# Moving the lower-half subtraction of the first experts' hidden layer from VectorE to GpSimd

**Trace summary.** How to read it: one execution, slowest core, us unless ns; L and a number is a source line. 1 busy time by engine, 2 the same in 40 slices (tenths; PEclk the granted TensorE clock), 3 DMA queues, 4 the chain that set the end, 5 groups by cost and what they waited for, 6 DMA issues and landing times.

```text
span 677.4 us, 18094 instructions
## 1 busy us (share of the span) xinstructions
PE 547.4 (81%) x6562; PEld 490.0 (72%) x6562; DVE 535.0 (79%) x1111; ACT 377.5 (56%) x604; POOL 375.3 (55%) x317
## 2 busy tenths in 40 slices
PE   5799999999997733799861765159999999999991
PEld 5698898989896632677741544149999999999981
DVE  3669899999999669699985898648788877888761
ACT  1566586877775351799862677305444554444531
POOL 8047688898889422766307783041455545455332
PEclk9899999999999776799995579669999999999997
DMA  8400112121212242799744532542455445545422
GB/s 299 133 1 2 63 41 80 40 80 41 78 41 79 72 111 106 224 298 272 227 155 128 164 110 66 145 83 52 73 76 79 79 79 72 73 80 80 63 25 23
DMA packets 58997, 67.63 MB, mean 100 GB/s; under 512 B 29025, under 2 KB 49250, under 8 KB 58658
## 3 DMA queue, kind: packets, MB, share of 16 engines
q1 hardware_dynamic: 48018, 46.91, 23.5%
q0 software_dynamic: 10896, 19.58, 15.8%
HBM read 44.83 MB, written 16.53 MB: 91 GB/s over the span
## 4 chain that ended last, share of the span: by engine, by line
PE 47%; DVE 23%; ACT 9%; issue 9%; DMA 6%; POOL 5%; DVEq 0%; POOLq 0%; SPq 0%; ACTq 0%
PE banks L1383 44%; POOL rv L554 2%; DMA out<-slot_region,lg 2%; DMA wb_region<-sorted_y,slots 2%; DVE w_region L1006 2%; DVE heads L998 1%; ACT slot_region L808 1%; PE banks L1599 1%; DVE heads L981 1%; DVE w_region L1011 1%; DVE w_region L988 1%; ACT w_region L815 1%; DMA wb_region<-wk 1%; POOL wb_region L632 1%; DVE x_res L1016 1%
## 5 line engine op out<-in xcount | busy, mean ns | idle before, releaser
L1383 PE MATMUL banks<-w_region 128*128 128x128 f16 (+6 forms) x1964 | 165.0, 243 | 21.0 <-DVE w_region L1176 8.9
L1383 PEld LDWEIGHTS banks<-w_region 128*128 128x128 f16 (+3 forms) x1964 | 150.6, 118 | 31.0 <-issue 10.0
L1383 PE MATMUL banks<-w_region,wb_region 128*128 (+1 forms) x1000 | 119.4, 277 | 10.5 <-DMA wb_region<-wk 7.1
L645 POOL DMA_INDIRECT out<-slot_region,lg x39 | 63.2, 1622 | 107.8 <-ACT slot_region L855 91.9
L1383 PE MATMUL banks<-slot_region,staging 128*128 128x128 f16 x1872 | 113.3, 222 | 4.0 <-DMA slot_region<-slot_region 4.0
L1383 PEld LDWEIGHTS banks<-w_region,wb_region 128*128 128x128 f16 (+1 forms) x1000 | 100.1, 106 | 21.3 <-issue 11.4
L1383 PEld LDWEIGHTS banks<-slot_region,staging 128*128 128x128 f16 x1872 | 110.2, 99 | 5.6 <-DMA slot_region<-slot_region 4.5
L815 ACT ACTIVATE wb_region<-wb_region 128x1024 f32<-128x1024 f32 x39 | 41.2, 1058 | 127.7 <-DVE wb_region L1225 127.7
L1216 DVE COPY staging<-w_region 128x2048 f16 x78 | 58.3, 750 | 45.4 <-PE banks L1383 44.3
L601 POOL DMA_INDIRECT slot_region<-normed_rows,index x39 | 44.1, 1130 | 42.0 <-DVE index L1191 20.7
L601 POOL DMA_INDIRECT slot_region<-gated_rows,index x39 | 41.8, 1071 | 32.2 <-DVE index L1191 20.6
(11 more groups left out here) (246 smaller groups left out, 1036.7 us busy)
## 6 DMA issues: line engine op xcount, KB each, us to landing
staging<-w_t SPq DMA_DIRECT2D x24, 512.0 KB
sorted_y<-slot_region SPq DMA_DIRECT2D x39, 128.0 KB, 3.9
w_region<-w_t SPq DMA_DIRECT2D x8, 512.0 KB
x_res<-x SPq DMA_DIRECT2D x4, 512.0 KB, 10.5
staging<-w_in SPq DMA_DIRECT2D x4, 512.0 KB
normed_rows<-w_region SPq DMA_DIRECT2D x16, 128.0 KB, 1.7
staging<-w_out SPq DMA_DIRECT2D x4, 512.0 KB
gated_rows<-wb_region SPq DMA_DIRECT2D x16, 128.0 KB, 2.2
```

The source lines that it names most:

```text
L645: g.indirect_dma_start(out=out, out_offset=bass.IndirectOffsetOnAxis(ap=back[:, j:j + 1], axis=0), in_=m.y[:, j % m.YB, 0, :], in_offset=N ...
L1383: return t.matmul(o, a, b, start=start, stop=stop)
```

**Old kernel.**

- median of three runs: 678.98 us
- profiled execution, its own time: 679.61 us
- its span: 677.4 us
- busy: TensorE (matmul): 547.4 us (81%)
- busy: VectorE: 535.0 us (79%)
- busy: ScalarE: 377.5 us (56%)
- busy: GpSimd: 375.3 us (55%)
- lower halves of the first experts (VectorE, L1232), first and last start: 277.9 and 349.5 us
- gathers of the first experts (GpSimd, L601), first and last start: 266.7 and 330.8 us

**Task.**

```python
xd = x2[st]                      # rows sorted by expert
for e in range(E):
    h = h + where(se == e, gelu(xd @ w_in[e] + b_in[e]), 0.0)
for e in range(E):
    y = y + where(se == e, h @ w_out[e] + b_out[e], 0.0)
out = zeros((T, Dm)).at[st].add(y * sp[:, None])
```

**Change tried.** GpSimd makes the lower half of slot j of the first experts, in its loop over slots, behind the gather of slot j + 5. VectorE no longer makes it. The wait for the upper half (`h_hi`) and the signal (`h_lo`) are the same; `m.hl`, `m.g` and `m.hh` keep their two buffers. The second layer's lower halves stay on VectorE.

```diff
@@ -604,6 +604,12 @@
+            def first_lo(j):
+
+                m = moes[0]
+                pool.wait_ge(sem("h_hi"), j + 1)
+                g.tensor_tensor(m.hl[:, j % 2], m.g[:, j % 2], m.hh[:, j % 2], ALU.subtract).then_inc(sem("h_lo"), 1)
+
             def slot_rows(layer):
@@ -618,6 +624,8 @@
                 for j in range(m.NSLOT + 3 * layer):
                     if j + m.AHEAD < m.NSLOT:
                         gather_rows(layer, j + m.AHEAD)
+                    if layer == 0:
+                        first_lo(j)
                     if layer == 1 and j >= 3:
                         scatter_y(j - 3)
@@ -1270,8 +1278,6 @@
                     if 0 <= s - 1 < n:
                         slot_bias(0, s - 1)
-                    if 0 <= s - LAG < n:
-                        slot_lo(0, s - LAG)
```

**Estimate beforehand.** It took GpSimd to bound the first experts' slots at 2.0 to 2.2 us against 1.90: 3 to 10 us lost over 33 slots, some 3 regained, about +5 us in sum, so 684 us, range 678.5 to 693.

**Effect.** Run time went up by 1.9%.

The kernel with the change takes 691.62 us (median of nine runs, 690.09 to 693.75) against 678.16 us for the kernel before, measured beside it: 13.5 us more, ratio 1.0193 with a 95% interval of 1.0174 to 1.0213.

The account below looks back on a forecast made before the run.

Parts of the forecast that it names:

- the pacer of the first experts' slots: First experts' slots: GpSimd replaces VectorE in setting the pace for the 33 slots that still gather, 3 to 10 us lost.
- The length of the subtraction: GpSimd's moved 128x256 subtraction: 0.67 us, from 2.13 us at 1,024 columns and 1.16 at 512.
- GpSimd's time for a slot: First experts' slots: gather, issue, gap and subtraction need 2.0 to 2.2 us of GpSimd, more than the 1.90 before.
- Contention between VectorE and GpSimd unpriced: First experts' slots: the two engines holding each other up was given no size, only named as a risk of slower.
- The other terms: 33 gathering slots lose 0.1 to 0.3 us each, 3 to 10 us; some 3 us return at the end.
- Some 3 us come back at the end: Last five subtractions: no gather lies between them and VectorE has spare time, so some 3 us are regained.
- The later start of gathers is covered: Gathers, each now behind a subtraction on GpSimd, start later but stay some four slots ahead; no cost was added.

**Why the direction was right and the size was not.**

The prediction said that GpSimd, with a gather and a subtraction for each slot in one queue, would become the pacer of the first experts' slots, and forecast about 5 us. GpSimd did become the pacer, and the kernel lost 13.5 us. The main cause is that GpSimd and VectorE hold each other up in SBUF. With the change, the subtraction of GpSimd in about every second slot starts beside VectorE's 128x1024 weight split, which reads two SBUF inputs, and takes 1.65 us where it takes 0.68 alone. Two slots then take 4.83 us where the kernel before took 3.80. When the split read one of its inputs from PSUM (and so left wrong lower halves of those weights), the kernel took 681.8 us and not 691.6; the same exchange on the kernel before moved nothing (ratio 1.0006).

Step by step:

- **The length of the subtraction, estimated at 0.67 us from GpSimd's operations of 1,024 and 512 columns: right.** It is 0.67 to 0.69 us whenever no conflicting VectorE operation is in its way.
- **GpSimd's time for a slot, 2.0 to 2.2 us, from a gather of 0.94 to 1.13, 0.30 of issue and 0.1 of gap: wrong.** Two errors hid each other. The pure work is less than forecast. Between the two operations lie 0.02 us one way and 0.16 the other, not 0.1 and 0.30, and a gather takes 0.97 us: with a subtraction of 0.68, a slot is 1.83 us, below the 1.90 of the kernel before. By its work alone GpSimd would have kept the pace. With contention the slot takes 2.38 us (first to 34th lower half, 275.53 to 353.92 us, 78.4 / 33). So the forecast direction came about by another road than its sum, and is in part luck.
- **"Contention between VectorE and GpSimd unpriced": the step that failed.** It was named and set to zero, and it was the larger part: 9.5 of the 13.5 us came back when the split alone was taken out of it. The profiles had the signs. VectorE was busy for 24.00 of 24 us, so a GpSimd operation had to meet something. And the gathers, 0.94 us at their shortest, mostly took 1.24 to 1.35 beside the splits. With the splits' input in PSUM the gathers' mean fell from 1.15 to 0.98 us. The other terms (3 to 10 us lost, 3 regained) give 0 to 7 us, in the middle 3.5; no term leads to the 5 that was forecast.
- **"Some 3 us come back at the end": wrong.** From the 34th to the last lower half the kernel before took 8.4 us (341.04 to 349.46) and the changed one 8.9 (353.92 to 362.86). In the last four of these slots GpSimd waits 0.5 to 1.6 us for ScalarE's upper half, so it is not GpSimd that sets the pace there, and the splits still ride along.
- **"The later start of gathers is covered": right for the changed kernel as it runs, not for a faster one.** At 4.83 us a pair TensorE's matmuls wait 0.4 us for a gather between 286 and 350 us. At the faster pace of the run with the PSUM input they waited 6.7 us, and the chain of work that ended last lay for 39% of that stretch in the flight of gathers. That run stays 0.5% above the kernel before (interval 0.25 to 0.78%), by 4.0 us. That this is near the forecast 5 us does not confirm the forecast, as GpSimd there waits 6.6 us for its input. These late gathers and VectorE's slower copy (0.59 us for 0.41) are the candidates for the rest. Their shares stay open.

The shift of the last lower half, 13.4 us, splits as follows: 33 slots took 15.3 us more (78.4 against 63.1), the first lower half started 2.4 us earlier, and the end took 0.5 us more.

The Trainium skill, SBUF — State Buffer, "Who interferes with whom", states that a VectorE instruction with two SBUF inputs contends with a GpSimd instruction that reads SBUF, since its second input comes through a read interface that both share, and that one with at most one SBUF input outside the two-port modes does not. The runs agree: the subtraction took 1.65 us beside the split with two SBUF inputs and 0.68 beside the one with a PSUM input, and VectorE's bias operation from PSUM stayed at 0.41 to 0.42 us in the mean in all of them. By that rule the conflict could have been priced from the code: one of VectorE's operations in every second slot is long and has two SBUF inputs.

The same section of the Trainium skill says that issue order decides who blocks. By the start times, the changed kernel's trace agrees: a subtraction that started 0.16 us after the split took 1.65 us and the split 1.28, and one that started 0.04 us before it took 0.69 us and the split 1.74. The run with the split cut into four pieces agrees only in part. The first piece started 0.08 us after a subtraction and took 0.87 us for 0.41. But the last piece started 0.26 us before the next subtraction, during a gather, and was still the one that waited (1.24 us, the subtraction 0.68). Why it lost its turn is not shown. GpSimd's subtraction was never held there between 286 and 350 us, the four pieces took 2.70 us instead of 1.4, and the time stayed at 691.3 us.

A rival reading is that the lower half merely arrives late through another engine's queue. It is excluded as the main cause: with the PSUM input the lower half still went through GpSimd's queue, and 9.5 of the 13.5 us were gone. And in the kernel before, an added GpSimd operation of the same size for which nothing in the slots waits cost 20 us (698.1 us), with VectorE's SBUF copy at 0.79 us for 0.41 and its lower half at 0.68 for 0.41.

**What to carry to other kernels.**

Moving elementwise work from a full VectorE to an idle GpSimd is not free of VectorE: price the moved operation once alone and once behind the longest VectorE operation with two SBUF inputs that runs beside it (here 0.68 and 1.65 us), and multiply by how often they meet. VectorE can be the one that waits (the split 1.74 us for 1.21), so price that side too. Cutting the long operation into pieces need not help, as the wait can change sides; taking one of its inputs from PSUM did. An operation of a mostly idle engine whose duration has two levels in the trace before (here the gathers, 0.94 to 1.03 and mostly 1.24 to 1.35 us) is the sign to look for.

**What was unexpected of the hardware.**

- Gathers too are lengthened by a VectorE operation with two SBUF inputs: 1.15 us in the mean beside the splits as they were, 0.98 with one input in PSUM.
- A GpSimd operation holds VectorE as well. Its 128x1024 float16 copy went from 0.41 us to 0.93 (median of the run with the added GpSimd operation), with no data shared between the two.
- Four 256-column operations with two SBUF inputs took 2.70 us beside GpSimd, more than twice the single one of 1,024 columns (1.21 us alone). Two of the four were lengthened (0.87 and 1.24 us), two were not (0.41).
